# A graph network's last layer: the last bias added to x1 on GpSimd in six pieces, the 64-column chunk moved ahead of the last full one, and part of the sources summed two chunks ahead

**Trace summary.** One profiled execution on the slowest core, in us unless ns is written; L12 is line 12 of the kernel. 1 busy time (PEld: TensorE's weight loads), 2 busy tenths in 40 slices (PEclk: granted clock), 3 DMA queues, 4 the chain that ended last, 5 costly groups with the idle time before them and its releaser, 6 DMA issues.

```text
span 812.4 us, 17394 instructions
## 1 busy us (share of the span) xinstructions
PE 663.3 (82%) x4408; PEld 404.0 (50%) x4408; DVE 479.0 (59%) x2220; ACT 282.7 (35%) x538; POOL 411.3 (51%) x428
## 2 busy tenths in 40 slices
PE   0287888887776777877688889879999999999994
PEld 0155555555555545555455545555455455455442
DVE  6856999999999899989733333335211630140145
ACT  3131555555544555545422222242211030120125
POOL 6777777777777777777777777750000000000000
PEclk9997888888898899889889999989999999999997
DMA  7422222222222222222222222212000000000022
GB/s 196 135 56 57 61 59 59 59 58 57 60 59 56 58 57 58 57 59 56 59 59 59 58 55 60 61 47 88 1 0 0 0 1 0 0 1 0 0 81 83
DMA packets 30683, 41.26 MB, mean 51 GB/s; under 512 B 9661, under 2 KB 21882, under 8 KB 30514
## 3 DMA queue, kind: packets, MB, share of 16 engines
q0 software_dynamic: 13712, 27.55, 13.3%
q1 hardware_dynamic: 15196, 11.09, 4.5%
q10 hardware_dynamic: 1734, 2.14, 1.0%
HBM read 35.68 MB, written 5.06 MB: 50 GB/s over the span
## 4 chain that ended last, share of the span: by engine, by line
PE 44%; POOL 28%; issue 12%; DVE 9%; DMA 4%; ACT 2%; DVEq 1%; ACTq 0%; POOLq 0%
POOL R L978 25%; PE acc L1783 18%; PE acc L1673 7%; PE acc L1802 5%; DMA R<-scaled_rows,row_col 4%; PE pst L1546 3%; DVE R L1327 2%; PE pst L1762 2%; DVE R L1325 2%; POOL A L978 2%; PE acc L1600 2%; PE acc L1642 2%; DVE R L1336 1%; POOL A L1946 1%; PE acc L1572 1%
## 5 line engine op out<-in xcount | busy, mean ns | idle before, releaser
L978 POOL DMA_INDIRECT R<-scaled_rows,row_col x399 | 385.5, 966 | 121.6 <-issue 116.7
L1673 PE MATMUL acc<-R 128*128 128x384 f16 (+13 forms) x1402 | 213.2, 285 | 59.6 <-DMA R<-scaled_rows,row_col 55.6
L1325 DVE TENSOR_SCALAR R<-iota,gcol 128x128 f16<-128x128 f16 x625 | 164.7, 268 | 16.1 <-PE acc L1642 11.3
L1327 DVE TENSOR_SCALAR R<-iota,gcol 128x125 f16<-128x125 f16 x625 | 172.0, 280 | 0.0
L1673 PEld LDWEIGHTS acc<-R 128*128 128x128 f16 x1402 | 110.0, 105 | 100.6 <-issue 30.9
L1336 DVE TENSOR_SCALAR R<-iota,rel_col 128x384 f16<-128x384 f16 x416 | 133.3, 332 | 34.0 <-PE acc L1673 32.2
L1783 PE MATMUL acc<-A,Yhl 128*128 x784 | 150.6, 353 | 0.0
L1112 ACT ACTIVATE A<-acc 128x500 f32 (+2 forms) x157 | 91.4, 584 | 157.6 <-PE acc L1642 156.3
L1642 PE MATMUL acc<-R 128*128 128x125 f16 x625 | 109.4, 245 | 26.5 <-DVE R L1327 21.2
L819 DVE SCALAR_TENSOR_TENSOR Yhl<-pst,dcc,Yhl 128x128 f32 (+1 forms) x81 | 23.5, 345 | 157.9 <-ACT Yhl L1169 135.6
L1783 PEld LDWEIGHTS acc<-A,Yhl 128*128 x784 | 70.0, 98 | 77.9
(11 more groups left out here) (199 smaller groups left out, 512.4 us busy)
## 6 DMA issues: line engine op xcount, KB each, us to landing
R<-scaled_rows,row_col POOLq DMA_INDIRECT x399
x_rows<-U SPq DMA_DIRECT2D x25, 64.0 KB
R<-degree_roots SPq DMA_DIRECT2D x1, 1600.0 KB, 6.3
U<-in_x_dram SPq DMA_DIRECT2D x24, 64.0 KB
out_dram<-A SPq DMA_DIRECT2D x6, 256.0 KB, 2.7
A<-in_x_dram ACTq DMA_DIRECT2D x2, 420.0 KB, 5.0
scaled_rows<-A SPq DMA_DIRECT2D x2, 420.0 KB
A<-in_x_dram ACTq DMA_DIRECT2D x2, 360.0 KB, 6.7
```

Source lines behind the costliest of these rows:

```text
L978: pool.indirect_dma_start(out=where[0:n, i, :], out_offset=None, in_=rows[:, :], in_offset=bass.IndirectOffsetOnAxis(ap=index[0:n], axis=0 ...
L1325: nc.vector.tensor_scalar(aoh[:, t % AHS, 0:P], iota16[:, 0:P], lo_col[:, bass.ds(c, 1)], None, ALU.is_equal)
L1327: nc.vector.tensor_scalar(aoh[:, t % AHS, P:P + KEYS], iota16[:, 0:KEYS], key_col[:, bass.ds(c, 1)], None, ALU.is_equal).then_inc(k_ao, 1)
L1673: v = nc.tensor.matmul(acc[:, h % 2, (c0 - HALF * h) * T:(c1 - HALF * h) * T], rows[:, i, part * F:(part + 1) * F], oh[:, i % OHS, (c0 - b ...
```

**Timings so far.**

| what | value |
|---|---|
| time, median of 3 | 812.59 us (811.59 to 813.09) |
| the profiled execution: its time | 814.34 us |
| its span | 812.4 us |
| PE matmuls busy | 663.3 us (82%) |
| DVE busy | 479.0 us (59%) |
| ACT busy | 282.7 us (35%) |
| POOL busy | 411.3 us (51%) |
| granted TensorE clock, mean | 0.918 |

**Computes.**

```python
def _gcn_conv(x, src, dst, W, b, n):
    h = x @ W
    # loops appended, deg = in-degree, dis = deg ** -0.5
    norm = dis[s] * dis[d]
    out = segment_sum(h[s] * norm[:, None], d, num_segments=n)
    return out + b

h = relu(batch_norm(gcn(x1, W1, b1), g1, be1))
h = relu(batch_norm(gcn(h, W2, b2), g2, be2))
h = relu(gcn(h, W3, b3))
h = gcn(h, W3, b3)                      # 3125 x 128
return layernorm(x1 + h)                # over the 128 features, no affine part
```

**Modification.**

- **Bias.** b3 is loaded once at the start as a row repeated on all 128 partitions. POOL adds it to the x1 rows in SBUF in six pieces, and DVE waits for the piece that holds its rows. ACT's pass S to U goes; PE turns the blocks out of S.
- **Loads of x1.** Three instead of two: blocks 0 to 7, and when they have landed, 8 to 16 and then 17 to 24.
- **Order of the chunks.** 0, 1, 2, 3, 4, then 6 (64 columns, one block of nodes), then 5 (512 columns, four blocks). The rows and stores follow it.
- **Sources 17 to 20.** They are added to chunks 0 and 1 first, and after that always to the chunk two places ahead; sources 21 to 24 then finish the chunk at hand.
- **DVE's order.** Chunk 1 is scaled ahead of the rows of chunk 0, and chunks 6 and 5 both ahead of their rows.
- **Last group.** Of its four blocks ACT writes two and DVE the other two. Each group has an output buffer of its own, seven instead of four.

```diff
@@ -157,6 +157,7 @@
         Wres = sb("Wres", [P, F], F32)
         bres = sb("bres", [1, F], F32)
         cols = sb("cols", [P, 7], F32)
+        b3_row = sb("b3_row", [P, F], F32)
         scl = sb("scl", [P, 16], F32)
         row_col = sb("row_col", [P, TB * NB], I32)
         rel_col = sb("rel_col", [P, KT], F16)
@@ -281,6 +282,7 @@
         s_cst = sem("s_cst")
         s_w = sem("s_w")
         s_w1 = sem("s_w1")
+        s_b3 = sem("s_b3")
         s_x = [sem(f"s_x{q}") for q in range(4)]
         s_sf = sem("s_sf")
         s_st = sem("s_st")
@@ -881,7 +883,8 @@
         k_mx = sem("k_mx")
         k_x1l = sem("k_x1l")
 
-        k_fa = sem("k_fa")
+        k_xb = sem("k_xb")
+        k_fd = sem("k_fd")
         k_ft = sem("k_ft")
         k_fv = sem("k_fv")
         k_fs = sem("k_fs")
@@ -901,7 +904,7 @@
         x1b = Aflat[:, 0:(NB - S1) * 2 * F].bitcast(F32).rearrange("p (c f) -> p c f", f=F)
         wabs = sb("wabs", [P, F], F32)
         wf = Aflat[:, DW:DW + 8 * 512].bitcast(F32).rearrange("p (a w) -> p a w", a=4)
-        of = Aflat[:, 3 * DW:3 * DW + 2 * OB * 512].bitcast(F32).rearrange("p (a w) -> p a w", a=OB)
+        of = Aflat[:, 3 * DW:3 * DW + 2 * NGR * 512].bitcast(F32).rearrange("p (a w) -> p a w", a=NGR)
         mvf = sb("mvf", [P, 4, 4, 2], F32)
         sdf = sb("sdf", [P, 4, 4], F32)
 
@@ -960,6 +963,12 @@
         def width(c):
             return min(QC, DW - QC * c)
 
+        def chunk_at(p):
+            return p if p < NCH - 2 else 2 * NCH - 3 - p
+
+        def blocks_at(p):
+            return min(4, NB - 4 * chunk_at(p))
+
         def span(c):
             return slice(QC * c, QC * c + width(c))
 
@@ -987,6 +996,14 @@
                     for i in range(*tiles_of(last, q)):
                         gather_in(pool, i, row_col[:, TB * j + i:TB * j + i + 1], xtab, ghl, k_ld[q],
                                   EREST if TB * j + i == KT - 1 else P)
+            pool.wait_ge(s_b3, 16)
+            for rows, a, e in ((x1a, 0, 4), (x1a, 4, 8), (x1a, 8, 12), (x1a, 12, S1), (x1b, 0, 3), (x1b, 3, NB - S1)):
+                if rows is x1a:
+                    pool.wait_ge(k_xe, 32 if a < 8 else 48)
+                else:
+                    pool.wait_ge(k_x1l, 16)
+                nc.gpsimd.tensor_tensor(rows[:, a:e, :], rows[:, a:e, :],
+                                        b3_row[:].unsqueeze(1).to_broadcast([P, e - a, F]), ALU.add).then_inc(k_xb, 1)
 
         def quick_sp(sp):
             sp.sem_inc(k_x1s, 16)
@@ -1023,15 +1040,20 @@
 
             sp.wait_ge(k_jd, NJ * 3)
             sp.wait_ge(k_x1s, 16 * NB + 16)
-            sp.dma_start(x1a, x1_dram[0:S1 * P, :].rearrange("(c p) f -> p c f", p=P)).then_inc(k_x1l, 16)
+            sp.dma_start(x1a[:, 0:8, :], x1_dram[0:8 * P, :].rearrange("(c p) f -> p c f", p=P)).then_inc(k_xe, 16)
+            sp.wait_ge(k_xe, 32)
+            sp.dma_start(x1a[:, 8:S1, :], x1_dram[8 * P:S1 * P, :].rearrange("(c p) f -> p c f", p=P)).then_inc(k_xe, 16)
             sp.dma_start(x1b, x1_dram[S1 * P:NPAD, :].rearrange("(c p) f -> p c f", p=P)).then_inc(k_x1l, 16)
             for g in range(NGR):
                 sp.wait_ge(k_fo, g + 1)
-                if g < NGR - 1:
-                    sp.dma_start(out[g * 512:(g + 1) * 512, :].rearrange("(c p) f -> p c f", p=P),
-                                 of[:, g % OB, :].rearrange("p (c f) -> p c f", f=F)).then_inc(k_out[g % OB], 16)
+                c = chunk_at(g)
+                if g == NGR - 1:
+                    sp.wait_ge(k_fd, 1)
+                if c < NGR - 1:
+                    sp.dma_start(out[c * 512:(c + 1) * 512, :].rearrange("(c p) f -> p c f", p=P),
+                                 of[:, g, :].rearrange("p (c f) -> p c f", f=F)).then_inc(k_out[g % OB], 16)
                 else:
-                    sp.dma_start(out[g * 512:N, :], of[0:LAST, g % OB, 0:F]).then_inc(k_out[g % OB], 16)
+                    sp.dma_start(out[c * 512:N, :], of[0:LAST, g, 0:F]).then_inc(k_out[g % OB], 16)
             for b in range(OB):
                 sp.wait_ge(k_out[b], 16 * ((NGR + OB - 1 - b) // OB))
 
@@ -1194,36 +1216,23 @@
 
 
             def roots(g):
-                w = min(4, NB - 4 * g)
+                w = blocks_at(g)
                 act.wait_ge(k_fv, g + 1)
                 nc.scalar.activation(sdf[:, g % 4, 0:w], mvf[:, g % 4, 0:w, 1], ACT.Sqrt, bias=eps[:],
                                      scale=1.0).then_inc(k_fs, 1)
 
             def outputs(g):
-                w = min(4, NB - 4 * g)
+                w = blocks_at(g)
                 act.wait_ge(k_fm, g + 1)
-                if g >= OB:
-                    act.wait_ge(k_out[g % OB], 16 * (g // OB))
-                for k in range(w):
-                    v = nc.scalar.activation(of[:, g % OB, k * F:(k + 1) * F], wf[:, g % 4, k * F:(k + 1) * F],
+                for k in range(w // 2 if g == NGR - 1 else w):
+                    v = nc.scalar.activation(of[:, g, k * F:(k + 1) * F], wf[:, g % 4, k * F:(k + 1) * F],
                                              ACT.Identity, bias=nshift[:, g % 4, k:k + 1], scale=sdf[:, g % 4, k:k + 1])
                 v.then_inc(k_fo, 1)
-            def with_bias(g):
-                w = min(512, NPAD - 512 * g)
-                act.wait_ge(k_se, NCH * 3 + g + 1)
-                if g >= 2:
-                    act.wait_ge(k_ft, g - 1)
-                nc.scalar.activation(U[:, (g % 2) * 512:(g % 2) * 512 + w], S[:, 512 * g:512 * g + w], ACT.Identity,
-                                     bias=cols[:, 6:7], scale=1.0).then_inc(k_fa, 1)
-            act.wait_ge(k_jd, NJ * 3)
-            act.wait_ge(k_x1s, 16 * NB + 16)
-            for g in range(NGR + 2):
+            for g in range(NGR + 1):
                 if g < NGR:
-                    with_bias(g)
-                if 1 <= g <= NGR:
-                    roots(g - 1)
-                if g >= 2:
-                    outputs(g - 2)
+                    roots(g)
+                if g:
+                    outputs(g - 1)
 
         def quick_dve(dve, vq):
             dve.sem_inc(k_yl, 1)
@@ -1482,22 +1491,22 @@
                 low(3, g, four(g))
 
             def scales(g):
-                w = min(4, NB - 4 * g)
+                w = blocks_at(g)
                 dve.wait_ge(k_fs, g + 1)
                 vq.step(nc.vector.reciprocal(sdf[:, g % 4, 0:w], sdf[:, g % 4, 0:w]))
                 stt(nshift[:, g % 4, 0:w], mvf[:, g % 4, 0:w, 0], -1.0, sdf[:, g % 4, 0:w], ALU.mult,
                     ALU.mult).then_inc(k_fm, 1)
 
             def rows(g):
-                w = min(4, NB - 4 * g)
+                w, c = blocks_at(g), chunk_at(g)
                 dve.wait_ge(k_ft, g + 1)
                 if g >= 4:
 
                     dve.wait_ge(k_fo, g - 3)
                 ps = pst if g % 2 else acc[:, 0, :].rearrange("p (c f) -> p c f", f=F)
-                for c0, c1, x1v, off in ((4 * g, min(4 * g + w, S1), x1a, 0), (max(4 * g, S1), 4 * g + w, x1b, S1)):
+                for c0, c1, x1v, off in ((4 * c, min(4 * c + w, S1), x1a, 0), (max(4 * c, S1), 4 * c + w, x1b, S1)):
                     if c0 < c1:
-                        lo, hi = c0 - 4 * g, c1 - 4 * g
+                        lo, hi = c0 - 4 * c, c1 - 4 * c
                         v = nc.vector.tensor_tensor(wf[:, g % 4, lo * F:hi * F].rearrange("p (c f) -> p c f", f=F),
                                                     ps[:, lo:hi, :], x1v[:, c0 - off:c1 - off, :], ALU.add)
                 vq.step(v)
@@ -1509,14 +1518,38 @@
                 v.then_inc(k_fv, 1)
                 if g:
                     scales(g - 1)
-            for c in range(NCH):
-                evacuate(3, c)
-                if c == 1:
-                    dve.wait_ge(k_x1l, 32)
-                if c >= 1:
-                    rows(c - 1)
-            rows(NGR - 1)
+            def halves():
+
+                g = NGR - 1
+                for k in (2, 3):
+                    v = nc.vector.tensor_scalar(of[:, g, k * F:(k + 1) * F], wf[:, g % 4, k * F:(k + 1) * F],
+                                                mvf[:, g % 4, k, 0:1], sdf[:, g % 4, k:k + 1], ALU.subtract, ALU.mult)
+                v.then_inc(k_fd, 1)
+
+            def rows_with_bias(g):
+                dve.wait_ge(k_xb, min(g + 1, 6))
+                rows(g)
+
+            def evacuate_at(p):
+                c = chunk_at(p)
+                dve.wait_ge(k_ch, NCH * 3 + p + 1)
+                stt(S[:, span(c)], acc[:, c, 0:width(c)], scl[:, 12:13], disB[:, span(c)], ALU.mult,
+                    ALU.mult).then_inc(k_se, 1)
+            evacuate_at(0)
+            evacuate_at(1)
+            rows_with_bias(0)
+            evacuate_at(2)
+            rows_with_bias(1)
+            rows_with_bias(2)
+            for p in (3, 4):
+                evacuate_at(p)
+                rows_with_bias(p)
+            evacuate_at(5)
+            evacuate_at(6)
+            rows_with_bias(5)
+            rows_with_bias(6)
```

(29 more changed lines are left out.)

**Effect.** Change in run time: -0.36%.

The kernel takes 809.11 us (median of 10 runs, 807.17 to 811.00) against 812.66 us for the kernel before beside it (10 runs, 810.50 to 813.99). The ratio is 0.9964 with a 95% interval of 0.9950 to 0.9978: 1.8 to 4.1 us faster.

A forecast was written before the change was run, and what follows sets the result against it. PE's matmuls were taken to bound the last convolution up to about 799 us, followed by an unhidden tail. The tail's steps put the last issue near 805.2 us, 2.7 us sooner; with about 4.5 us landing, 809.9 us, range 808.5 to 811.5.

The forecast's parts named there:

- The tail between the last full chunk and the last issue shortens: Behind PE's last convolution: summed steps of scaling, rows, statistics and block writes bring the last issue near 805.2 us, 2.7 us sooner.
- ACT's bias pass holds up the rows of the last full chunk: Before the change, rows begin 3.1 us after scaling began, because ACT's bias pass, chunk 4's rows and the small chunk intervene.
- PE's wait of 1.01 us goes: Low half of the last four sources: 16 matmuls instead of 8, about 3.5 us, run while DVE makes it, removing the wait.
- up to 1 us of new wait: At chunk 3's turn: it follows only 0.3 us of small-chunk matmuls, and DVE scales chunk 3 behind chunk 2's rows.
- PE bounds the chunks up to 799 us: In the last convolution, PE's matmuls set the time up to about 799 us; an unhidden DVE, ACT and store tail follows.
- The landing tail of about 4.5 us should stay: After the last issue: the last store becomes 256 KB, but its landing tail stays about 4.5 us.
- POOL's pieces have slack: POOL's bias additions: x1 landed 6.7 us after issue; serial loads would end near 786 us, long before the rows need them.
- The scenario in which they slow DVE: Strongest opposing case: POOL's additions slow DVE and are late, delaying PE and later turns; 4 us lost, time 814.3 us.

**Why the prediction was right, and which steps of it were not.**

The forecast was 809.9 us, in a range of 808.5 to 811.5 us, with a gain of 2.7 us. Measured were 809.11 us and a ratio of 0.9964 (0.9950 to 0.9978); in the profiles, the time from the last product with W3 to the end fell by 2.30 us, from 38.54 to 36.24. "Us in" below counts from the start of that product. The last full chunk is chunk 5 (512 columns, four blocks of nodes); the small chunk has 64 columns and one block, of which 53 rows are stored. One profile was taken of each kernel.

- **The main cause is the order of the last two groups of nodes.** With all of the change but the old order of the chunks (and so without the split of the last group) that time is 38.74 us and the whole kernel's ratio 1.0003 (0.9983 to 1.0022): nothing is seen of the gain. With the new order and ACT writing all of the last group it is 36.42 us. So the order brings 2.32 us: 1.21 us because the last store is issued earlier (33.19 against 34.40 us in) and 1.11 us because the end follows that issue sooner (3.23 against 4.34 us). With the old order, DVE computes the shift for chunk 4's group behind four blocks of rows, and ACT then writes nine blocks in a row up to the last store. With the one-block group in between, the shift comes 1.74 us sooner (28.80 against 30.54 us in), and four of the nine writes run beside DVE's last rows.
- **The tail between the last full chunk and the last issue shortens: right.** The prediction summed this tail from its steps. Its terms make 6.15 us, but its own issue time, 805.2 against a chunk ready at 798.8 in the middle, needs 6.4. It took 5.96 us (798.33 to 804.29), against 9.24 us before (798.66 to 807.90).
- **ACT's bias pass holds up the rows of the last full chunk: wrong.** The prediction named it among the causes of their late start. With the bias moved to POOL and nothing else the kernel took 811.85 us (ratio 0.9991, 0.9976 to 1.0005); those rows began 27.94 us in, as before, and the last store was issued at the same point, 34.05 against 34.04 us. DVE's own rows of chunk 4 and ACT's nine writes held it up.
- **PE's wait of 1.01 us goes, against up to 1 us of new wait, so the last full chunk is ready 24.4 to 25.4 us in (798.3 to 799.3 on the clock of before): wrong in the size.** It was ready 26.47 us in. The new wait, at the turn of chunk 3, is 1.75 us, 0.75 more than the most that was allowed. Another 0.3 us fit the turn of chunk 4, which now also stands ahead of the last full chunk and has no term in the sum. The 0.63 us of the small chunk stand ahead of it too: the prediction doesn't name them as a term, but its 798.3 to 799.3 come out of 798.69 only with them. The last issue, forecast 31.3 us in (805.2 less 773.86), came at 32.43 us.
- **The premise under that, that PE bounds the chunks up to 799 us: wrong once the tail is short.** With DVE back in its old order PE had the last full chunk ready 25.34 us in, 1.13 us sooner than with the whole change, and its scaling began only at 26.53: DVE came late, not PE. DVE has 11 us of work from chunk 2's scaling to chunk 5's. In the three kernels that differ in DVE's order and in the summing ahead, the last issue follows from when that work begins and how long DVE idles in it. Scaling chunk 3 ahead of the rows of chunk 2 moved nothing: PE's wait fell from 1.75 to 0.61 us there, 0.92 us came up one turn later, and the last full chunk and the last issue came where they had.
- **Hence a part of the change costs time.** Without the summing ahead and with DVE's old order the time to the end is 35.38 us, 0.86 us less than with them; with DVE's old order alone it is 35.55 us. On the last issue alone these are 0.82 and 0.52 us. This rests on one profile each: the ratios of whole runs (0.9969 and 0.9970, against 0.9964 for the whole change) don't separate them.
- **"The landing tail of about 4.5 us should stay": wrong, by 0.69 us in the gain's favour.** It is 3.81 us. In the three kernels that store the 53-row group last, it is 4.31 to 4.50 us, in the five that store a full group last 3.23 to 3.81 us.
- **"POOL's pieces have slack": right.** The additions ended at 786.51 us, and the rows of chunk 4, the first to need the last pieces, began at 796.47. The scenario in which they slow DVE did not come: DVE's one addition of 128x512 that ran beside them took 681 ns, and the five in the kernel before took 677 to 681 ns. The Trainium skill, page "SBUF — State Buffer", section "Who interferes with whom", says that a DVE instruction with at most one SBUF input, outside the 2-port modes, doesn't contend with GpSimd. This addition has one input in PSUM, and the trace agrees. The 814.3 us that the prediction gave for this scenario don't follow from its terms: 4 us lost in place of 2.7 won make 812.6 + 4 = 816.6 us.

So the forecast held partly by luck, as errors offset each other. The last full chunk was ready 1.53 us later than the middle of the forecast, the tail up to the issue was 0.44 us shorter than the forecast used, and the landing 0.69 us shorter; together 0.40 us, which is the 2.70 forecast less the 2.30 measured. On the whole time, 2.30 us of the fall are seen in the profiles of the changed part. The interval (1.8 to 4.1 us) holds that. Whether there is a gain ahead of it stays open: the start of the last product with W3 scatters by 4.7 us over eight kernels.

**What to carry to other kernels.**

Try the smallest group next to last, not last: what an engine owes for the group before it is then settled behind one block of work and runs beside the final group, and the final store isn't the short, slow one. Before shortening a wait of the busiest engine, ask who is next in line to bound the end. Here that was DVE: when its order was put back, PE was ready 1.13 us sooner and the last store went out only 0.52 us sooner. And when a change has a part that starts work ahead, look at when the *first* pieces come out, not only the last: here the middle chunks came 0.97 us later.

**What the runs showed of the hardware.**

- **A store of 53 rows is slow for its size.** 26.5 KB moved at 17 to 24 GB/s where it moved alone, a full group of 128 partitions at about 240 to 290 GB/s: between a tenth and a seventeenth. The Trainium skill, page "DMA: Bandwidth & Descriptors", section "Why a DMA increments its semaphore by 16 and not by 1", says that the number of engines a DMA uses is the largest up to 16 that divides the outer dimension of both its access patterns. By that rule 53 rows, a prime number, go through one engine, and the trace agrees: with the small store alone, the 16 DMA engines were busy 7 to 9% of the time, a little over one of them.
- **POOL's price of the addition.** A 128x512 piece took 1263 to 1268 ns, against 681 ns for DVE's addition of that shape with one input in PSUM, 1.9 times as long. The Trainium skill, page "GPSIMD Engine Reference", section "Engine selection", gives about twice for operations of two inputs; the trace agrees.
